# First block's neighbour attention: the transpose of a tile's output moved from the tail to the head of TensorE's step

## The diff under test

In TensorE's loop the transpose of the output of tile i-3 (`turn_out`) is issued as the first thing of step i. Before, it was the last thing of step i, behind the weighing of tile i-1. The waits inside `turn_out` and the loops of the other engines are as they were.

```diff
             score(0)
             for i in range(NT + 3):
+                if 3 <= i:
+                    turn_out(i - 3)
                 if 1 <= i <= NT:
                     turn(i - 1, 2)
                     turn(i - 1, 3)
                 if i + 1 < NT:
                     score(i + 1)
                 if i < NT:
                     turn(i, 0)
                     turn(i, 1)
                 if 1 <= i <= NT:
                     weigh(i - 1)
-                if 3 <= i:
-                    turn_out(i - 3)
```

## The program it belongs to

```python
def _window_attention(q, k, v, rel_bias):
    ...
    def score_step(_, w):
        off = w - HALF                       # HALF = 32, w = 0 .. 64
        ks = jax.lax.dynamic_slice_in_dim(kp, w, S, axis=2)
        s = jnp.einsum('bhsd,bhsd->bhs', qh, ks) * scale
        s = s + rel_bias[off + WINDOW][None, :, None]
        valid = (pos + off >= 0) & (pos + off < S)
        s = jnp.where(valid[None, None, :], s, -jnp.inf)
        return (None, s)
    _, scores = jax.lax.scan(score_step, None, jnp.arange(NWIN))
    attn = jax.nn.softmax(scores, axis=0)

    def out_step(acc, aw):
        a, w = aw
        vs = jax.lax.dynamic_slice_in_dim(vp, w, S, axis=2)
        return (acc + a[..., None] * vs, None)
    out, _ = jax.lax.scan(out_step, jnp.zeros_like(qh), (attn, jnp.arange(NWIN)))
    return out.transpose(0, 2, 1, 3).reshape(B, S, D_MODEL)
...
win_out = _window_attention(h @ wq_loc + bq_loc, h @ wk_loc + bk_loc, h @ wv_loc + bv_loc, rel_bias)
```

## Where the time went without the edit

| what | value |
|---|---|
| median of 3 runs | 2757.38 us |
| the profiled execution's own time | 2756.85 us |
| its span | 2755.1 us |
| busy over the span: PE, DVE, ACT, POOL | 86%, 62%, 50%, 54% |
| VectorE in the phase, mean of one: add L538, negated maximum L553, copy L559 | 950, 953, 683 ns |
| VectorE in the phase, mean of one: reciprocal L564, multiply L567 | 245, 292 ns |
| ScalarE's exponentials L591, all 256 of the phase | 73.0 us busy |
| ScalarE in the phase, mean of one: copy L597, copy L602 | 572, 265 ns |

### One profiled run, no edit

How to read it: one execution, slowest core, us unless ns; L and a number is a source line. 1 busy time by engine, 2 the same in 40 slices (tenths; PEclk the granted TensorE clock), 3 DMA queues, 4 the chain that set the end, 5 groups by cost and what they waited for, 6 DMA issues and landing times. The chain is left out here.

```text
span 2755.1 us, 49686 instructions
## 1 busy us (share of the span) xinstructions
PE 2372.6 (86%) x19160; PEld 1309.7 (48%) x19160; DVE 1715.3 (62%) x2425; ACT 1391.0 (50%) x3120; POOL 1486.4 (54%) x870
## 2 busy tenths in 40 slices
PE   3676478876976999999999999999999957887697
PEld 2454236744863444444444444444444423774486
DVE  6655795587565555556555655556556359558755
ACT  3553257754952444444444444444444435775595
POOL 3000260154021888888888888888888956015402
PEclk9786699998985999999999999999999989899898
DMA  2100002100200000000000000000000000210021
GB/s 75 41 4 2 26 0 52 27 13 20 45 27 9 1 1 1 1 1 1 1 1 1 1 1 1 1 1 1 1 1 1 1 26 1 52 27 13 20 44 30
DMA packets 37696, 39.16 MB, mean 14 GB/s; under 512 B 14724, under 2 KB 26136, under 8 KB 37464
## 3 DMA queue, kind: packets, MB, share of 16 engines
q1 hardware_dynamic: 37464, 35.98, 5.3%
HBM read 15.52 MB, written 1.05 MB: 6 GB/s over the span
## 5 line engine op out<-in xcount | busy, mean ns | idle before, releaser
L1516 POOL TENSOR_TENSOR bh_acc<-bh_acc,bh_pt 128x1024 f32<-128x1024 f32 x448 | 1057.4, 2360 | 164.3 <-ACT bh_pt L1734 115.1
L1654 DVE TENSOR_REDUCE bh_mx<-bh_psM 128x2 f32<-128x1024 f32 x512 | 625.7, 1222 | 466.4 <-PE bh_psM L1546 466.4
L1734 ACT ACTIVATE bh_pt<-bh_psS 128x1024 f32<-128x1024 f32 x512 | 524.2, 1024 | 596.1 <-PE bh_psS L1564 577.6
L1561 PE MATMUL bh_psS<-bh_qT,bh_kT 64*128 64x512 f32 x2048 | 525.4, 591 | 0.0
L1576 PE MATMUL bh_psO<-bh_pt,bh_v 128*64 128x512 f32 x2048 | 495.7, 605 | 0.0
L1564 PE MATMUL bh_psS<-bh_row,bh_sel 64*128 64x512 f32 x1024 | 408.1, 792 | 0.0
L1546 PE MATMUL bh_psM<-bh_kr,bh_qr 64*128 64x512 f32 x1024 | 236.2, 456 | 14.9 <-DVE bh_mx L1654 13.3
L1576 PEld LDWEIGHTS bh_psO<-bh_pt,bh_v 128*64 128x64 f32 x2048 | 124.3, 136 | 241.5 <-issue 152.7
L1561 PEld LDWEIGHTS bh_psS<-bh_qT,bh_kT 64*128 64x128 f32 x2048 | 193.8, 186 | 88.8 <-issue 62.4
L1546 PEld LDWEIGHTS bh_psM<-bh_kr,bh_qr 64*128 64x128 f32 x1024 | 99.8, 189 | 244.5 <-issue 240.0
L1667 DVE RECIPROCAL bh_psW<-bh_psW 128x128 f32<-128x128 f32 x128 | 121.6, 954 | 87.0 <-PE bh_psW L1587 87.0
(11 more groups left out here) (467 smaller groups left out, 4477.3 us busy)
## 6 DMA issues: line engine op xcount, KB each, us to landing
f_wqkv<-in_wqkv SPq DMA_DIRECT2D x6, 768.0 KB, 4.1
f00b_vs<-f_V SPq DMA_DIRECT2D x32, 128.0 KB, 2.4
f01b_vs<-f_V SPq DMA_DIRECT2D x32, 128.0 KB, 2.3
f10b_vs<-f_V SPq DMA_DIRECT2D x32, 128.0 KB, 2.4
f11b_vs<-f_V SPq DMA_DIRECT2D x32, 128.0 KB, 2.4
g_tab<-in_tables SPq DMA_DIRECT2D x1, 2048.0 KB, 9.2
f_w<-in_w SPq DMA_DIRECT2D x4, 341.0 KB
a_v<-a_v SPq DMA_DIRECT2D x8, 144.0 KB, 2.8
```

Of the source, the lines that this page charges most:

```text
L1516: pool.tensor_tensor(acc[:, j % 2], acc[:, j % 2], pt[:, n % RING], ALU.add).then_inc(k.summed, 1)
L1561: pe.matmul(psS[:, 2 * (n % 2) + h, :], kT[half[h], group(j) % 2, kt * P:(kt + 1) * P], qT[half[h], j % 3, :], start=True, stop=False)
L1654: dve.tensor_reduce(mx[:, j % 2, q, :, c], psM[:], axis=AX.X, op=ALU.max).then_inc(k.topped, 1)
L1734: act.activation(pt[:, n % RING], psS[:, 2 * (n % 2):2 * (n % 2) + 2, :], ACT.Exp).then_inc(k.exped, 1)
```

## Forecast, written ahead of the run

The prediction took the phase as bound by a loop between TensorE and ScalarE, not one engine's work. Steps of 8.55 us would become about 6.8, saving 1.7 us over 15 steps, some 26 us: 2731 us, range 2721 to 2742.

## Measured

Faster: a run takes 0.85% less time than it did.

The changed kernel takes 2732.9 us (median of 4 runs, 2731.18 to 2735.14) beside 2756.76 us for the kernel before (4 runs, 2754.68 to 2758.07). The ratio is 0.9915, with a 95% interval of 0.9897 to 0.9932: 24 us faster. The profiled execution is the longest of the four, 2735.14 us; its span is 2733.4 us (2755.1 before), 21.7 us shorter.

A forecast was written before the change was run, and what follows sets the result against it.

The forecast's parts named there:

- The main cause: Loop between TensorE and ScalarE: ScalarE stands still through the weighing, 55.7 us over 15 tiles; the change removes this.
- The claim that the transpose's input would be ready at the head of the step: TensorE, output transpose: its input is ready at the step's head, since the weighing just before waited for the same division.
- The gaps in TensorE's stream: TensorE, before weighing loads: unexplained gaps, 14.1 us in sum, up to 2.0 us each, expected to stay.
- strongest other side: TensorE's gaps limit instruction arrival and grow by what the waits lose: about 2763 us; chance of slower 0.02.
- 32.1 us of waiting weight loads: TensorE's weight loads waiting for ScalarE's exponentials; taking off all, 2.1 us a step, would leave 6.4 us.
- other floors: Work per tile that limits the gain: VectorE 5.7 us, ScalarE 6.0 us, besides TensorE's unexplained gaps of 14.1 us.
- 8.55 us: Length of a step before the change, taken as (250.4 - 122.2)/15 from the output transposes.
- The forecast of 6.8 us: Expected step after the change, 1.7 us less, over 15 steps some 26 us.

## Afterwards

### Why the prediction was right, and where two of its terms were not

The forecast was 2731 us, faster by 26 us; measured were 2732.9 us, faster by 24 us.

**The main cause, as forecast.** ScalarE ended each step with the copy of a tile's output, whose transpose TensorE issued behind the weighing. It stood still through the weighing, up to 5 us a step, with exponentials at hand that needed nothing from it. TensorE then paid, idling 1.98 us in 13 of 15 steps until four of these exponentials and a copy were done. With the transpose at the head of the step that wait is gone: TensorE's idle time for ScalarE fell from 27.2 to 0.9 us between the first and the last weighing. That it is this wait and not TensorE's order was shown from both sides. With TensorE's order as before and only ScalarE's copy taken one step later, the kernel took 2731.45 us against 2753.81 us for the kernel before in the same series, ratio 0.9915, the whole gain. With the changed order and ScalarE's copy held back behind the weighing, it took 2750.13 us: 20 of 23 us lost again.

**The claim that the transpose's input would be ready at the head of the step: right.** The weighing just before waits for the same division, and the changed kernel's transposes of outputs follow it without idle time in the steady steps.

**The gaps in TensorE's stream, taken as constant: wrong.** The prediction let the unexplained gaps stay as they were and named their growth as the way to the other side. They grew, from 14.0 to 28.6 us between the first and the last weighing, and took back over half of the 26.3 us of waits. They come every 126 or 127 matmuls with their loads, some 256 instructions, in the midst of runs where nothing is waited for. From the stop that ended at 105.55 us to that at 213.46 us there are 28 such blocks, 3.85 us each, and the instruction queue moved 28 packets of some 16 KB in that time. A tile has 273 pairs of weight load and matmul, 2.16 blocks or 8.3 us, and a step lasts 8.1 us: TensorE is held, for most of the phase, by the arrival of its instructions. The strongest evidence is the kernel with half the weighing instructions, each with twice the columns of weights. It keeps TensorE busy 6 us longer in the phase and still takes 16 us less (2714.14 us, where the changed kernel would take 2730.4 us by its ratio), with 0.9 us of such stops. Moving half the columns in the score matmuls, with the number of instructions as it was, left the time at 2729.01 us, but that removed little work and says little. Before the change the 1.98 us of idle time a step hid part of this arrival. That is inferred from the growth of the stops; no run tests it alone.

The 3.85 us is not a fixed rate. Where the clock is at its lower level, TensorE's own work fills a block: from 142.45 to 154.42 us, at a mean granted clock of 0.72, three blocks passed with one stop at their end, 4.0 us each. In the kernel of before with only the copy delayed, with a clock of 0.90 instead of 0.83 from first to last weighing, a block took 3.67 us.

The prediction named this as its strongest other side and put the kernel at 2763 us by it, a number it gave no working for. The mechanism was half right: the gaps did grow, but by 0.55 of what the waits lost, and what the clock gave back is missing from it.

The Trainium skill, page "Runtime: NRT & Kernel Launch", section "Instruction fetch mechanics", states that instructions are refilled in blocks of 16 KiB, 256 instructions, and that crossing a boundary is "mostly hidden". The trace agrees on the block: 126 or 127 pairs between stops, and packets of some 16 KB. It does not agree on the cost: a stop here costs 0.3 to 2.1 us, and the measurement decides.

**The clock: left out, and worth 10.5 us.** After the idle 1.98 us, TensorE's eight transposes took 2.07 us instead of 1.04 in 11 of 13 steps, and the 128 score matmuls behind them up to 2.4 us instead of 1.69. The granted clock reads 0.50 in the slow rows and 1.00 in the fast ones, the levels of 1.2 and 2.4 GHz. In the changed kernel the mean granted clock of the phase rose from 0.74 to 0.81, and the same 4240 matmuls took 100.8 us instead of 112.4. The gain of 10.5 us between the first and last weighing, by difference, is nearly all this term. That the idle time held the clock down is supported from both sides: from first to last weighing the clock was 0.75 before, 0.76 with the copy held back behind the weighing, where idle time of over 1 us ahead of these transposes is back, and 0.83 and 0.90 in the two kernels that lack it. How much it gives back is less sure. These two kernels differ by 6.7 us of matmul time, and the kernel with scores of half the width, which lacks the idle time too, shows 0.79. The Trainium skill, page "TensorE: Matmul & The Clock Gate", section "What's actually happening", says that the default state is throttled and activity releases it. These rows agree: the lower level follows the idle time in most steps.

**The sum.** Waits -26.3, stops +14.6, matmuls -10.5 make -22.2 us over the 15 steps. The forecast had only the first term: 32.1 us of waiting weight loads over 15 steps, 2.1 us a step, cut to 1.7 because other floors were near. That size was itself rough. The 32.1 us came from a stretch with some 12 of the 15 steps, and a load's wait is not all lost to the matmuls; TensorE's own idle time for ScalarE in the 15 steps was 27.2 us. So the wait and its removal were foreseen, and that the number came within 2 us was partly luck: two terms left out, +14.6 and -10.5 us, nearly cancel. In the kernel with only the copy delayed they came to about +14.8 and -17.1 us in its profile.

**The level of a step was misread.** 8.55 us came from dividing the time from the first output transpose to the last by 15, but the last three stand only 0.9 us from one another, behind the last weighing. From weighing to weighing the step was 9.55 us, and is 8.08 us now. The forecast of 6.8 us was thus wrong in level and near in difference (1.7 forecast, 1.48 measured). The floors by VectorE and ScalarE, near 6 us, did not bind: with half the weighing instructions a step falls to 6.58 us.

### What to carry to other kernels

When an engine ends its step on a piece of work that nobody needs soon, and that piece waits for the tail of another engine's step, look at what stands behind it in program order: the price is that next work, begun late, and not the piece. Either side can be moved; delaying the consumer by one step gave here the same 0.9915 as issuing the producer earlier. Before counting a removed wait in full, see whether the engine has idle gaps labelled "issue" at even distances in instructions: here they grew when the waits went, and once they bound, fewer and larger instructions took 16 us off although they meant more work.

### What the runs showed of the hardware that was not expected

- TensorE, fed with small matmuls (about 10 ns each in the weighing), stopped after every 126 or 127 pairs of weight load and matmul for 0.3 to 2.1 us. One such block took 3.85 us on average in the changed kernel and 3.67 us with only the copy delayed; the instruction queue moved 28 packets of some 16 KB in the 28 blocks counted.
- 128 score matmuls, 32 rows by 32 columns of weights, took 1.69 us with 96 columns moved and 1.67 us with 48; at the lower clock level (0.50 granted) 2.39 and about 1.85 us.
- 64 matmuls with 96 rows by 64 columns of weights and 9 columns moved took 2.04 us, 128 with 32 columns of weights 1.2 to 1.3 us: 32 ns against 10 ns each.
